# Second layer of a two-layer graph network: norms one step ahead instead of two, statistics one unit later

**Profiler page.** The page is one execution under the profiler, slowest core; times in us unless marked ns, Lnnn a source line. Parts: engine busy times, 40 slices in busy tenths (PEclk is TensorE's granted clock), DMA queues, the critical chain, the costliest instruction groups (busy, mean ns, idle before and its releaser), DMA issues.

```text
span 1629.6 us, 34213 instructions
## 1 busy us (share of the span) xinstructions
PE 1343.7 (82%) x11755; PEld 1298.4 (80%) x11755; DVE 1489.0 (91%) x4213; ACT 1342.0 (82%) x3528; POOL 1130.6 (69%) x994
## 2 busy tenths in 40 slices
PE   1489999999999999999999995366676666767776
PEld 0479999999999999999999995366676666667675
DVE  6669999999999999999999988599999998999987
ACT  0579999899989898898999992488888888888886
POOL 5678888877766777777777400777777777777771
PEclk9999999999999999999999999689878898887877
DMA  3565766666656666666677556288888888888864
GB/s 97 163 167 151 190 188 187 177 173 185 174 168 184 188 184 170 181 170 181 189 184 190 151 161 170 67 222 219 224 218 227 221 221 223 218 223 221 223 172 114
DMA packets 469364, 298.75 MB, mean 183 GB/s; under 512 B 35662, under 2 KB 438084, under 8 KB 469190
## 3 DMA queue, kind: packets, MB, share of 16 engines
q1 hardware_dynamic: 433942, 243.28, 54.1%
q0 software_dynamic: 35248, 53.28, 13.0%
HBM read 203.78 MB, written 104.34 MB: 189 GB/s over the span
## 4 chain that ended last, share of the span: by engine, by line
PE 33%; DVE 25%; POOL 23%; issue 10%; ACT 3%; DMA 3%; SPq 1%; DVEq 0%; ACTq 0%; POOLq 0%
POOL xe L1125 17%; DVE st L1225 6%; POOL xn L1125 6%; PE c_p L1620 5%; PE c_p L1621 4%; DVE sel L1334 4%; PE c_p L1623 3%; DVE lr L1441 3%; PE t_p L1608 3%; PE t_p L1606 2%; DVE ot L1321 2%; PE t_p L1607 2%; PE t_p L1603 2%; PE y_p L1638 2%; PE y_p L1639 2%
## 5 line engine op out<-in xcount | busy, mean ns | idle before, releaser
L1116 POOL DMA_INDIRECT xe<-in_x,idx_t x516 | 647.3, 1255 | 221.5 <-issue 137.3
L1125 POOL DMA_INDIRECT xe<-x_d,idx x332 | 336.8, 1014 | 134.8 <-issue 100.6
L1528 ACT ACTIVATE an<-xn,nbias,rstd 128x128 f32<-128x128 f32 x783 | 326.7, 482 | 3.0 <-DVE nbias L1259 3.0
L1225 DVE BATCH_NORM_STATS2 st<-xn 128x6 f32<-128x256 f32 x843 | 310.0, 413 | 7.7 <-DMA xe<-in_x,idx_t 3.9
L1531 ACT ACTIVATE ae<-xe,nbias,rstd 128x128 f32<-128x128 f32 x522 | 226.3, 482 | 0.0
L1620 PE MATMUL c_p<-w1a,th 128*128 128x129 f32 x1044 | 216.1, 289 | 0.0
L1621 PE MATMUL c_p<-w1b,th 128*128 128x129 f32 x1044 | 202.6, 276 | 0.0
L1225 DVE BATCH_NORM_STATS2 st<-xe 128x6 f32<-128x256 f32 x446 | 174.2, 411 | 28.8 <-DMA xe<-x_d,idx 28.7
L1334 DVE TENSOR_SCALAR sel<-row,plc_t,alpha 128x256 f32<-128x256 bf16 x522 | 195.9, 415 | 3.8 <-DVE alpha L1298 0.5
L1623 PE MATMUL c_p<-relk,ot 128*128 128x129 bf16 x1566 | 176.7, 221 | 0.0
L1345 DVE TENSOR_SCALAR cs<-th,plc 128x256 f32<-128x256 f32 (+2 forms) x489 | 167.3, 407 | 0.0
(11 more groups left out here) (220 smaller groups left out, 3720.0 us busy)
## 6 DMA issues: line engine op xcount, KB each, us to landing
xn<-in_x SPq DMA_DIRECT2D x130, 384.0 KB, 6.2
x_d<-xn SPq DMA_DIRECT2D x130, 384.0 KB, 7.5
xn<-x_d SPq DMA_DIRECT2D x194, 256.0 KB, 4.5
out<-xn SPq DMA_DIRECT2D x194, 256.0 KB, 2.9
plr<-place_d SPq DMA_DIRECT2D x65, 256.0 KB, 3.6
tyr<-types_d SPq DMA_DIRECT2D x65, 256.0 KB, 5.5
xe<-in_x,idx_t POOLq DMA_INDIRECT x522, 3.8
xe<-x_d,idx POOLq DMA_INDIRECT x332
```

What stands on the lines that cost most here:

```text
L1116: nc.gpsimd.indirect_dma_start(out=xe_of(u)[:, e, :], out_offset=None, in_=x, in_offset=bass.IndirectOffsetOnAxis(ap=idx_t[:, j:j + 1], ax ...
L1125: nc.gpsimd.indirect_dma_start(out=xe2_of(u)[:, k, :], out_offset=None, in_=x1_d, in_offset=bass.IndirectOffsetOnAxis(ap=idx2[:, j:j + 1], ...
L1225: return v.bn_stats(st[:, j % 2, c:c + 2, :].rearrange("p c t -> p (c t)"), rows_.rearrange("p r d -> p d r"))
L1528: a(an[:, u % 2, i, :], xs_of(u)[:, i, :], ACT.Relu, bias=nbias[:, j % 2, c:c + 1], scale=rstd[:, j % 2, c:c + 1])
```

**Old kernel.**

- median of three: 1630.63 us (1629.55 to 1631.99)
- profiled execution: its own time, its span: 1634.4 us, 1629.6 us
- busy: PE, DVE, ACT, POOL: 82%, 91%, 82%, 69%
- gathers of the second layer (L1125) into xe and xn: 332 and 108
- mean of one gather on POOL: 1014 and 1013 ns
- chain that ended last: POOL xe, POOL xn (L1125): 17%, 6%

**Task.**

```python
# x: (100000, 128) f32; src, dst: (50000,), sorted by dst; edge_type_200: (50000,)
edge_index = jnp.stack([src, dst])
h = jnp.maximum(_layernorm(x, axis=-1), 0.0)
x = x + _L0_gnn_ref(h, relation_embedding, W1, b1, w2, edge_index, edge_type_200)   # attention layer
h = jnp.maximum(_layernorm(x, axis=-1), 0.0)
x = x + _L1_gnn_ref(h, src, dst)

def _L1_gnn_ref(feats, src, dst):             # the second layer
    msgs = feats[src]
    agg = jax.ops.segment_sum(msgs, dst, num_segments=n_nodes)
    deg = jax.ops.segment_sum(jnp.ones_like(dst, dtype=feats.dtype), dst, num_segments=n_nodes)
    return jnp.where((deg > 0)[:, None], agg, feats)
```

**Change tried.** The number of steps that ScalarE's norms stand ahead becomes an argument of the layer: it stays 2 for the first and becomes 1 for the second. Two things read it: the loop of ScalarE (`norm2(s + L2.ahead)`, from `L2.first_step` on), and `statistics_steps`, which puts the last statistics of a batch that begins at unit lo, and its variance, at step `lo - ahead - 2`. That step was lo - 4 and becomes lo - 3; L2.first_step moves with it.

```diff
             class Layer:
-                def __init__(self, n):
+                def __init__(self, n, ahead):
                     self.n = n
-                    self.ahead = 2
+                    self.ahead = ahead
...
-            L1, L2 = Layer(1), Layer(2)
+            L1, L2 = Layer(1, 2), Layer(2, 1)
```

**Forecast.** The prediction took the issue of gathers on GpSimd to bound the second layer. Its sum was 1630.6 + 0, down to 1627.7 us; it forecast 1630 us, 8 times in 10 between 1625 and 1635.

**After the run.** The edit hardly moved the run time (+0.18%).

The changed kernel takes 1634.04 us (median of 30, 1629.80 to 1638.41) against 1630.94 us (median of 30, 1628.36 to 1633.02): ratio 1.0018, 95% interval 1.0013 to 1.0024. It is slower by about 3 us.

What follows compares the result with a forecast made beforehand.

Steps and rivals of the forecast that it cites:

- the gathers set the pace, at 1.31 us each: Second layer: issue of gathers on GpSimd is the bound, about 1.31 us per gather including about 0.3 us issue gap.
- the change adds no instruction and so does not touch this rate: Second layer: no instruction added or removed, so the rate of about 1.31 us per gather stays; term 0.
- the additions keep 2 to 3.6 us of lead over the sums they need: VectorE's additions, second layer: one step less lead, sums still ready 3.6 us early, 2 us for the slowest there.
- the 2 us of its working: Lead remaining for the slowest sums in the part read, which ended at 1304.2 and were added at 1312.0 before.
- The way to slower that was named: VectorE waits 0.5 us in some 46 unit pairs, 23 us, half absorbed: 1641 us; slower by over 0.2%: 0.24.
- the tail stays: End chain of statistics, norms and two units' matmuls is not shortened; at most 2.9 us of addition and selection leaves.
- the 0.2% that was thought likeliest: Whole kernel: the case of a time within 0.2% of before, given a chance of 0.52.

**Why the prediction was wrong.**

**The main cause.** The change makes the gathers of the second layer longer. VectorE makes a selection matrix for each unit of 8 groups of nodes in five tensor_scalar operations, 256 to 512 columns wide, that read f32 from SBUF and write it there. A gather on GpSimd that runs beside them takes more than the usual 0.997 us: in the changed kernel up to 1.3 us, once 1.6 us. Even units issue the widths 256, 384, 384, 512, 256 and odd units 256, 512, 384, 384, 256. With the statistics one unit later, the even units' order falls into the steps that had the odd units' order, and the reverse. In every second step VectorE runs no small operations of the norms around the selection, and there the second operation of the burst is now 512 columns wide in place of 384. The gathers that start 0.3 to 0.7 us into the burst of such a step, 21 before and 20 after, went from 1.026 to 1.197 us in the mean. The stretch of the 440 gathers (what each takes above 0.995 us, summed) rose from 8.6 to 10.6 us in the traces, the time from the first to the last gather from 580.0 to 582.2 us, and the kernel from 1630.94 to 1634.04 us.

What shows it: the changed kernel with only the order of the five operations reversed took 1631.53 us (stretch 8.3 us), and the kernel before with only that reversal took 1635.43 us (stretch 11.2 us). The gathers that start in the place named above had a mean of 1.029 and 1.221 us there. With the five operations replaced by sums that last as long, norms one step ahead took 1623.58 us and two steps 1623.06 us, and the stretch was under 1 us in both. So the loss needs the selection operations and not VectorE's time alone. The sums also read and write fewer columns, and no run separates that from the kind of operation.

The Trainium skill has a mechanism that would do this (SBUF — State Buffer, "SBUF: two separate sides"): GpSimd and VectorE share one pair of SBUF ports, an exclusive lock, and a VectorE operation in a two-port mode keeps GpSimd from writing the descriptors of its DMAs. By the Trainium skill's page VectorE: DVE Perf Modes ("What auto-detection actually checks") a one-source operation from SBUF to SBUF can take such a mode. The runs fit it in which operations hurt: tensor_scalar does, and the tensor_reduce that took its place does not (the 187 gathers that met it with norms two steps ahead had a mean of 0.997 us); that ports are what they meet at is not shown. The first page says that the loser is blocked for the whole instruction. Here an instruction is one selection operation of 0.35 to 0.48 us, and the 185 gathers of the changed kernel that met some lost 0.05 us in the mean, most of them under 0.1 us and the worst 0.6 us, though VectorE's burst lasts 1.7 us. So GpSimd was held up in a part of that time only.

**That the gathers set the pace, at 1.31 us each — right.** After the change GpSimd still has 0.3 us between gathers and never waits longer. In the eight kernels that were traced the time followed the length of the gathers, but for one that is named below.

**That the change adds no instruction and so does not touch this rate — this step failed.** The prediction took the length of a gather as fixed and put the term at nothing. It rose by 2.1 us over the 440 gathers. The trace before had the sign against it: a median of 0.997 us and a mean of 1.014 us, times 440, are 7 to 8 us of stretch in a part of the kernel that has no slack. What moves beside a bound engine may change the length of its instructions; the term belonged in the sum, with the size of a few us and either sign.

**That the additions keep 2 to 3.6 us of lead over the sums they need — right in that no wait came, too narrow as a reading.** Near the place that the prediction read, the closest sums ended at 1303.03 and were added at 1304.99, the 2 us of its working. Over the whole layer the closest had about 0.7 us, still without a wait. VectorE waited for sums twice, at the very end, 5.6 and 1.2 us (2.9 and 1.2 before).

**The way to slower that was named, VectorE waiting 0.5 us in each pair of units and 1641 us — did not happen.** With only the addition moved one unit earlier, so with the same short lead, the kernel took 1630.87 us, ratio 1.0005 (0.9996 to 1.0014).

**That the tail stays — right.** From the last gather's end to the end there were 31.3 us before and 30.8 us after.

**Size and range.** The forecast was 1630 us, between 1625 and 1635, with no change as its sum. 1634.04 us lies in that range, and 3.1 us is 0.19%, just within the 0.2% that was thought likeliest; but the interval, 0.13 to 0.24% slower, leaves no room for no change. That the range held was luck: no term of the sum could have given 3 us in this direction. Of the 3.1 us the two traces show 2.1 us in the gathers, and 0.5 us less in the tail. The rest, about 1.5 us, is not shown; the start of the first gather alone differs by 5 us between the eight traces (1013.2 to 1018.2 us), behind a first layer whose code is the same in all.

**Left open.** Why a gather that starts there suffers from a second operation of 512 columns and hardly from one of 384 was not taken apart: the traces don't show what GpSimd does inside a gather. With only the selection moved one unit earlier the stretch was 13.8 us, more than the changed kernel's 10.6, but its median, 1632.99 us, was not higher (ratio 1.0022, 1.0010 to 1.0033, against 1.0018); one trace per kernel doesn't settle whether that is the execution or a difference that VectorE absorbs.

**What to carry to other kernels.**

When GpSimd's DMAs set the pace, compare the mean of their length with the median. The difference times their number can be what neighbours on VectorE cost (7 to 8 us here), and a change in what runs beside them can move it, even one that adds no work. Then look in the timeline for what overlaps the long ones; a different operation of the same length in its place, and a reversal of order inside the burst, tell contention from waiting. Sorting the long ones by when they start within the neighbour's burst shows where the loss lies. A schedule change worth less than that stretch can't be judged by the waits alone.

**What the runs showed of the hardware that was not expected.**

- A gather of 128 rows on GpSimd took 0.992 to 1.034 us beside additions, statistics and sums on VectorE, and up to 1.68 us beside f32 tensor_scalar operations from SBUF to SBUF (the longest with only the selection moved); all 79 gathers above 1.03 us in the trace after the change overlapped one of these.
- What such a gather lost went with when it started and with the order of widths: 0.3 to 0.7 us into a burst, in steps without the small operations, 20 gathers of the changed kernel had a mean of 1.197 us where the second operation was 512 columns wide, and 21 of the kernel before 1.026 us where it was 384.
- The selection operations seem to suffer too: in the changed kernel the 24 that met no gather took at most 0.353, 0.417 and 0.482 us at 256, 384 and 512 columns, and those beside a gather up to 0.524, 0.589 and 0.561 us. The five of a unit lasted 1.71 us in the mean, the sums in their place 1.65 us.
- The order of five operations within 1.7 us, the same work in the same place, moved the whole kernel by 2.5 us (changed) and 4.5 to 4.7 us (before, 1635.43 against 1630.94 and 1630.73 us).
